# The last convolution by halves of two images, with its second convolution in two column tiles

### What is the reference?

```python
def conv_bn(x, w, scale, shift, pad, relu):
    y = lax.conv_general_dilated(x, w, (1, 1), [(pad, pad), (pad, pad)], dimension_numbers=DN)
    y = y * scale[None, :, None, None] + shift[None, :, None, None]
    return jax.nn.relu(y) if relu else y
xl = lax.cummax(conv_bn(x, w_l, s_l, o_l, 1, True), axis=3, reverse=True)
xr = lax.cummax(conv_bn(x, w_r, s_r, o_r, 1, True), axis=3)
xt = lax.cummax(conv_bn(x, w_t, s_t, o_t, 1, True), axis=2, reverse=True)
xb = lax.cummax(conv_bn(x, w_b, s_b, o_b, 1, True), axis=2)
x1 = conv_bn(xl + xr + xb + xt, w2, s2, o2, 1, False)     # 32 -> 64 channels, 3x3
x2 = conv_bn(x, w1, s1, o1, 0, False)                     # 64 -> 64 channels, 1x1
return jax.nn.relu(x1 + x2)                               # added to the residual x
```

### What was edited?

It reorders the padded copies so that an image's two copies stand together, and lets TensorE start a half's branches after that half's four copies. The 1x1 convolution moves behind the branches and runs in two column tiles. Each half's 16 passes are shared: ACT does branches 0 and 1 (no ReLU, since the scan starts from 0), VectorE branches 2 and 3, in both directions, and the scan is done by halves. The second convolution takes an even image in columns 0 to 63 and an odd one in columns 64 to 127, by halves. Its scale, its shift (added to that of `x2` beforehand) and `x2` come in with one VectorE pass; four transposes and four VectorE passes, which take the ReLU too, add the result to `X`. The scales are loaded to both halves of the partitions, one transfer more.

```diff
@@ -122 @@
-        for low in range(2):
-            for b in range(B):
+        for b in range(B):
+            for low in range(2):
                 src = m.PS[0:C, b // 2, (b % 2) * N:(b % 2 + 1) * N].rearrange("c (h w) -> c h w", h=HH)
                 a.copy(padded[low * C:(low + 1) * C, b, 1 - low:1 - low + HH, 1:1 + WW], src).then_inc(m.sem("norm_pad"), 1)
 
@@ -1851 @@
-        so4, so = sb("so4", [P, 2]), sb("so", [C, 4])
+        so4, so = sb("so4", [P, 2]), sb("so", [P, 4])
-        x2 = sb("x2", [C, T])
+        x2, y = sb("x2", [P, HALF]), sb("y", [P, HALF])
-        nw = 6
+        nw = 7
@@ -1869 @@
+        image = lambda buf, br, b: order(buf, br, b, 1).rearrange("p b h w -> p (b h) w")
+        inner = lambda br, b: pp[MID * br:MID * (br + 1), b, 1:1 + HH, 1:1 + WW]
+        branch = lambda br, h, b: m.PS[MID * br:MID * (br + 1), 2 + h, b * N:(b + 1) * N].rearrange("p (h w) -> p h w", h=HH)
+        turns = [[(br, b) for br in two for b in range(2)] for two in ((0, 1), (2, 3))]
+
         @block.sync
         def _(sp):
-            for dst, src in ((w4, "l3_w4"), (w2, "l3_w2"), (w1, "l3_w1"), (so4, "l3_so4"), (so, "l3_so"), (keep, "keep")):
+            for dst, src in ((w4, "l3_w4"), (w2, "l3_w2"), (w1, "l3_w1"), (so4, "l3_so4"), (keep, "keep")):
                 sp.dma_start(dst[:], w[src]).then_inc(S("w"), 16)
+            for odd in range(2):
+                sp.dma_start(so[odd * C:(odd + 1) * C, :], w["l3_so"]).then_inc(S("w"), 16)
 
         @block.gpsimd
         def _(g):
@@ -1883 @@
         @block.tensor
         def _(t):
             norm_tensor(t, m)
-            t.wait_ge(m.sem("norm_pad"), 2 * B * (m.pads + 1))
             t.wait_ge(S("w"), 16 * nw)
             for h in range(2):
-                t.matmul(m.PS[0:C, 4 + h, :], w1[:], m.XT[0:C, h * HALF:(h + 1) * HALF], start=True, stop=True)
-            for h in range(2):
+                t.wait_ge(m.sem("norm_pad"), 2 * B * m.pads + B * (h + 1))
                 for j, (dy, dx) in enumerate(PAIRS):
                     last = t.matmul(m.PS[:, 2 + h, :], w4[:, j, :], xp[:, 2 * h:2 * h + 2, dy:dy + HH, dx:dx + WW],
                                     start=(j == 0), stop=(j == len(PAIRS) - 1))
                 last.then_inc(S("branch"), 1)
             codes.most_tensor(t)
-            t.wait_ge(S("pp"), 4)
-            for j, (dy, dx) in enumerate(TAPS):
-                for h in range(2):
-                    last = t.matmul(m.PS[0:C, h, :], w2[:, j, :], pp[:, 2 * h:2 * h + 2, dy:dy + HH, dx:dx + WW], start=(j == 0), stop=(j == 8))
-            last.then_inc(S("x1"), 1)
-            back_tensor(t, m)
+            for h in range(2):
+                for odd in range(2):
+                    rows, b = slice(odd * C, (odd + 1) * C), 2 * h + odd
+                    last = t.matmul(m.PS[rows, 4, h * N:(h + 1) * N], w1[:], m.XT[0:C, b * N:(b + 1) * N],
+                                    start=True, stop=True, tile_position=(0, odd * C))
+            last.then_inc(S("x2_ps"), 1)
+            for h in range(2):
+                t.wait_ge(S("pp"), 8 * (h + 1))
+                for j, (dy, dx) in enumerate(TAPS):
+                    for odd in range(2):
+                        rows, b = slice(odd * C, (odd + 1) * C), 2 * h + odd
+                        last = t.matmul(m.PS[rows, h, 0:N], w2[:, j, :], pp[:, b, dy:dy + HH, dx:dx + WW],
+                                        start=(j == 0), stop=(j == 8), tile_position=(0, odd * C))
+                last.then_inc(S("x1"), 1)
+            for h in range(2):
+                t.wait_ge(S("y"), h + 1)
+                for k in range(2):
+                    last = t.transpose(m.PS[:, 5 - 2 * h, k * P:(k + 1) * P], y[:, (2 * h + k) * P:(2 * h + k + 1) * P], m.ident[:])
+                last.then_inc(S("y_back"), 1)
 
         @block.scalar
         def _(a):
@@ -1906 @@
             a.wait_ge(S("w"), 16 * nw)
             for h in range(2):
                 a.wait_ge(S("branch"), h + 1)
-                for br in range(4):
+                for br, b in turns[0]:
                     r = slice(MID * br, MID * (br + 1))
-                    for b in range(2):
-                        a.activation(order(seq, br, 2 * h + b, 1).rearrange("p b h w -> p (b h) w"),
-                                     m.PS[r, 2 + h, b * N:(b + 1) * N].rearrange("p (h w) -> p h w", h=HH),
-                                     ACT.Relu, bias=so4[r, 1:2], scale=so4[r, 0:1]).then_inc(S("seq"), 1)
-            for h in range(2):
-                a.activation(x2[:, h * HALF:(h + 1) * HALF], m.PS[0:C, 4 + h, :], ACT.Identity, bias=so[:, 3:4], scale=so[:, 2:3]).then_inc(S("x2"), 1)
-            a.wait_ge(S("x1"), 1)
-            for h in range(2):
-                a.activation(m.Y[:, h * HALF:(h + 1) * HALF], m.PS[0:C, h, :], ACT.Identity, bias=so[:, 1:2], scale=so[:, 0:1]).then_inc(S("x2"), 1)
+                    a.activation(image(seq, br, 2 * h + b), branch(br, h, b), ACT.Identity, bias=so4[r, 1:2], scale=so4[r, 0:1]).then_inc(S("seq"), 1)
+                if h == 1:
+                    a.wait_ge(S("x2_ps"), 1)
+                    a.activation(x2[:], m.PS[:, 4, :], ACT.Identity, bias=so[:, 3:4], scale=so[:, 2:3]).then_inc(S("x2"), 1)
+                a.wait_ge(S("pp_zero"), 1)
+                a.wait_ge(S("top"), h + 1)
+                for br, b in turns[0]:
+                    a.copy(inner(br, 2 * h + b), image(top, br, 2 * h + b)).then_inc(S("pp"), 1)
 
         @block.vector
         def _(v):
@@ -1924 @@
             norm_vector(v, m, 1e-6)
             codes.first_vector(v)
             v.wait_ge(S("w"), 16 * nw)
-            v.wait_ge(S("seq"), 16)
-
-            do(v.tensor_tensor_scan(top[:], keep[:], seq[:], 0.0, ALU.mult, ALU.max))
-            v.wait_ge(S("pp_zero"), 1)
-            for br in range(4):
-                r = slice(MID * br, MID * (br + 1))
-                for b in range(B):
-                    ins = v.tensor_copy(pp[r, b, 1:1 + HH, 1:1 + WW], order(top, br, b, 1).rearrange("p b h w -> p (b h) w"))
-                    ins.then_inc(S("pp"), 1) if b == B - 1 else do(ins)
+            do(v.tensor_tensor(so[:, 3:4], so[:, 1:2], so[:, 3:4], ALU.add))
+            for h in range(2):
+                half = slice(h * HALF, (h + 1) * HALF)
+                v.wait_ge(S("branch"), h + 1)
+                for br, b in turns[1]:
+                    r = slice(MID * br, MID * (br + 1))
+                    do(v.tensor_scalar(image(seq, br, 2 * h + b), branch(br, h, b), so4[r, 0:1], so4[r, 1:2], ALU.mult, ALU.add))
+                v.wait_ge(S("seq"), 4 * (h + 1))
+
+                v.tensor_tensor_scan(top[:, half], keep[:, half], seq[:, half], 0.0, ALU.mult, ALU.max).then_inc(S("top"), 1)
+                v.wait_ge(S("top"), h + 1)
+                v.wait_ge(S("pp_zero"), 1)
+                for br, b in turns[1]:
+                    v.tensor_copy(inner(br, 2 * h + b), image(top, br, 2 * h + b)).then_inc(S("pp"), 1)
             codes.rounds_vector(v)
-            v.wait_ge(S("x2"), 4)
-            do(v.tensor_tensor(m.Y[:], m.Y[:], x2[:], ALU.add))
-            v.tensor_scalar(m.Y[:], m.Y[:], 0.0, None, ALU.max).then_inc(m.sem("y_ready"), 1)
-            back_vector(v, m)
+            v.wait_ge(S("x2"), 1)
+            for h in range(2):
+                cols = slice(h * N, (h + 1) * N)
+                v.wait_ge(S("x1"), h + 1)
+                v.scalar_tensor_tensor(out=y[:, cols], in0=m.PS[:, h, 0:N], scalar=so[:, 0:1], in1=x2[:, cols],
+                                       op0=ALU.mult, op1=ALU.add).then_inc(S("y"), 1)
+            for h in range(2):
+                v.wait_ge(S("y_back"), h + 1)
+                for k in range(2):
+                    x = m.X[:, 4 * h + k:4 * h + k + 3:2, :]
+                    back = m.PS[:, 5 - 2 * h, k * P:(k + 1) * P].rearrange("p (o c) -> p o c", o=2)
+                    do(v.scalar_tensor_tensor(out=x, in0=back, scalar=0.0, in1=x, op0=ALU.max, op1=ALU.add))
     m.norms += 1
-    m.backs += 1
     m.pads += 1
```

### Where does the old version spend its time?

How to read it: one execution, slowest core, us unless ns; L and a number is a source line. 1 busy time by engine, 2 the same in 40 slices (tenths; PEclk the granted TensorE clock), 3 DMA queues, 4 the chain that set the end, 5 groups by cost and what they waited for, 6 DMA issues and landing times. The chain is left out here.

```text
span 949.4 us, 9082 instructions
## 1 busy us (share of the span) xinstructions
PE 680.6 (72%) x2720; PEld 427.7 (45%) x2720; DVE 558.7 (59%) x1295; ACT 423.2 (45%) x672; POOL 246.4 (26%) x182
## 2 busy tenths in 40 slices
PE   5553899999579654696756499965768675597870
PEld 3442677777357232344425489842223441271120
DVE  1974767777453533234535977352145669769965
ACT  3004678787354242536733131024068442069940
POOL 5991577887410101005814000000000000000000
PEclk9999999999679867797676775557879955559995
DMA  3430000000040100200005000010000000000000
GB/s 107 120 86 1 1 1 1 1 1 1 21 72 0 38 0 13 58 1 0 1 0 157 1 1 1 0 53 0 0 14 1 1 15 0 0 1 0 0 0 11
DMA packets 16151, 18.48 MB, mean 19 GB/s; under 512 B 10826, under 2 KB 11915, under 8 KB 15592
## 3 DMA queue, kind: packets, MB, share of 16 engines
q1 hardware_dynamic: 16104, 17.92, 7.3%
HBM read 17.02 MB, written 0.26 MB: 18 GB/s over the span
## 5 line engine op out<-in xcount | busy, mean ns | idle before, releaser
L608 POOL TENSOR_TENSOR l0f_hid_lo<-l0f_hid,l0f_hid_hi 114x512 fp32r<-114x512 f32 (+1 forms) x75 | 98.0, 1314 | 54.7 <-ACT l0f_hid_hi L690 53.8
L786 DVE TENSOR_TENSOR l0f_hid<-l0f_silu,PS 114x512 f32<-114x512 f32 x96 | 65.6, 686 | 42.3 <-ACT l0f_silu L707 41.1
L644 PE MATMUL PS<-l0f_xs,l0w_hi 128*114 128x512 f32 x192 | 78.8, 411 | 0.0
L644 PE MATMUL PS<-l0f_xs,l0w_lo 128*114 128x512 f32 x192 | 77.7, 405 | 0.0
L707 ACT ACTIVATE l0f_silu<-PS 114x512 f32<-114x512 f32 x96 | 57.6, 600 | 31.6 <-PE PS L644 30.6
L2234 PE MATMUL PS<-l3f_ring,l3f_slots 128*32 128x512 f32 x128 | 54.6, 637 | 13.3 <-DVE l3f_ring L2344 13.3
L690 ACT CAST l0f_hid_hi<-l0f_hid 114x512 fp32r<-114x512 f32 x96 | 59.1, 615 | 2.4 <-DVE l0f_hid L786 1.8
L1254 POOL TENSOR_TENSOR l2c_den<-l2c_far,l2c_den 128x1024 f32<-128x1024 f32 x16 | 37.5, 2363 | 62.6 <-ACT l2c_den L1406 62.5
L1581 PEld LDWEIGHTS PS<-l2f_w,l2f_hid 128*128 128x128 f32 x256 | 44.0, 246 | 17.9 <-ACT l2f_hid L1619 13.5
L1581 PE MATMUL PS<-l2f_w,l2f_hid 128*128 128x64 f32 x256 | 41.9, 323 | 13.5 <-ACT l2f_hid L1619 13.0
L136 PE MATMUL PS<-ident,Xn 128*64 128x128 f32 x64 | 14.4, 402 | 50.3 <-DVE Xn L111 50.3
(11 more groups left out here) (541 smaller groups left out, 1531.9 us busy)
## 6 DMA issues: line engine op xcount, KB each, us to landing
l0w_raw<-in_l_w SPq DMA_DIRECT2D x32, 170.5 KB, 3.2
l3k_edge<-in_edges SPq DMA_DIRECT2D x2, 1024.0 KB, 9.4
l2c_wqkv<-in_l_wqkv SPq DMA_DIRECT2D x1, 1152.0 KB
l0w_w<-in_l_w SPq DMA_DIRECT2D x8, 142.5 KB
l2f_raw<-in_l_w SPq DMA_DIRECT2D x2, 512.0 KB
l1c_pos_w<-in_l_pos_w SPq DMA_DIRECT2D x1, 784.0 KB, 4.9
l1c_vrow<-l1c_vimg SPq DMA_DIRECT2D x7, 88.0 KB, 3.6
l1f_raw<-in_l_w SPq DMA_DIRECT2D x2, 256.0 KB
```

The costliest lines, as they stand in the source:

```text
L608: g.tensor_tensor(hid_lo[0:k, q % HIDS, :], hid[0:k, q % HIDS, :], hid_hi[0:k, q % HIDS, :], ALU.subtract).then_inc(S("low_pool"), 1)
L644: last = t.matmul(m.PS[0:k, (one, two)[z], :], half[:, e, z, a:a + k], xs[:, h * HALF:(h + 1) * HALF], start=(half is ew.hi), stop=(half i ...
L786: v.tensor_tensor(hid[0:k, at % HIDS, :], silu[0:k, at % RING0, :], m.PS[0:k, two, :], ALU.mult).then_inc(S("free"), 1)
```

### How long did it take before?

| | us |
|---|---|
| median of three runs (lowest, highest) | 961.41 (951.66, 964.45) |
| the profiled execution, its time | 951.24 |
| its span, first to last instruction | 949.4 |
| TensorE busy, share of span | 680.6, 72% |
| VectorE busy | 558.7, 59% |
| ACT busy | 423.2, 45% |
| POOL busy | 246.4, 26% |
| mean granted TensorE clock | 0.794 of full speed |

### Did it help?

Faster: a run takes 2.9% less time than it did.

The changed kernel takes 932.38 us (median of four runs, 928.87 to 935.85), the kernel before, run beside it, 962.57 us (951.66 to 964.45): **ratio 0.9707, 95% interval 0.9645 to 0.9769**. Forecast were 930 us and 28.3 us less. The profiled execution took 935.47 us with a span of 933.6 and a mean granted clock of 0.787; TensorE is busy for 680.3 us (73%), VectorE 562.6 (60%), ACT 419.9 (45%).

What follows compares the result with a forecast made beforehand. Bound: a relay of ACT, VectorE and TensorE waiting in turn, nothing hidden. 4.3 us saved before S plus 24.0 behind it make 28.3 off an average of 957.2, so 930 us; range 921 to 939, with four rivals 918 to 943.

Steps and rivals of the forecast that it cites:

- The forecast's case: Whole kernel: the engines' relay around the second convolution breaks up, 28.3 us less, 930 us; chance 0.80.
- S: End of the last branch matmul in the changed stage, forecast at 648.4 us; later steps are counted from it.
- signs named for a wrong forecast: Record pairs 0.4 us apart, VectorE passes over 0.7 us, TensorE idle before the second half, or stage shortened but span not.
- the signs of a right one: Branches 0.8 us earlier; convolution in two spans of about 4 us, no gap over 1 us, full clock; stage 28 us shorter.
- Branches: Branch matmuls before the second convolution: 12.97 us from first full-width matmul to end, clock rising 4.8 us after start.
- The passes: Each half's passes, scan and copies: 5.1 us; slow VectorE passes (2.7 for four) would delay images to S + 5.8, 0.3 off.
- Tiles in series: Rival, second convolution: neighbouring column tiles wait for each other, 15.1 us replace 8.1, time 936; chance 0.05.
- a drain at each change: Rival, second convolution: alternating tiles drain at every change, 54.7 us at half clock instead of 8.1, time 975; chance 0.02.
- The loads do not stand bare: Denies a second-convolution rival: two 137 ns weight loads per pair not overlapped, convolution 17.9 us, time 939; chance 0.02.
- The rival with images at S + 8: Halves do not interleave: half-1 images late, TensorE idles 2.5 us, convolution up to 12 us, time 935; chance 0.04.
- a different clock at its start is worth 1.3 either way: Next stage's first block: 5.17 us at half clock against 3.90 at full, so 1.3 gained or lost.
- The rival by which ten microseconds go back: Next stage: clock stays low through all eight blocks, 1.27 us each, 10 of the 28 lost, time 940; chance 0.07.

### Why was the prediction right?

The forecast's case came about: the relay broke up as said. That the sum met the stage to 0.1 us (28.2 measured, 28.3 said) is partly luck. Two of its terms were mis-sized and cancelled: 5.0 us were gained up to S, where 4.3 were forecast, and 23.2 behind it, where 24.0 were. Two of the signs named for a wrong forecast did appear, VectorE's passes over 0.7 us and a TensorE idle before the second half; the gap stayed under the 1 us that the signs of a right one allowed, and cost no clock.

- *Start of the branches.* 7.89 us after the stage's first instruction forecast (635.4 less 627.51), 7.86 measured. The copies for the third convolution's stage cost 0.2 where I counted nothing; the wait for its transfer shrank from 5.5 to 4.9 and covered the rest.
- *Branches: the term that was too large.* 12.97 forecast, 12.32 measured. The clock rose 3.6 us after their first matmul, not 4.8: 0.65 gained, within the bounds given.
- *The passes: the term that was too small.* I put VectorE's passes at 1.8 for four, beside ACT's 2.0. They took 2.96: 0.71 each, above my upper end of 0.68, which I had taken from ACT's. The nearest row had neither transposed writing (0.18) nor two per-partition operands (0.12 together). The copies were shorter than said (1.35 and 1.45 for 1.6), the scan as said (1.23 for 1.2). A half's chain is thus 5.76 (652.84 to 658.60), not 5.1, and the second half queues behind the first on VectorE until 658.44, so the delay counts twice, which the bound "0.3 off" for slow passes had left out: images at S + 6.4 instead of S + 5.1. That is the gap of 0.87, and the stage's end at S + 12.3 instead of 11.4.
- *Second convolution.* 4.11 a half for 4.05; a pair takes 0.228 on average for 0.224 of line 1098. It starts at S + 1.43 for 1.5. Tiles in series and a drain at each change are refuted (single file, as in the run with the taps image by image, stands at 0.216 a record). The loads do not stand bare either: 72 of 136 ns run under pairs 0.228 apart. Here too the trace disagrees with the sentence of the Trainium skill (TensorE: Matmul & The Clock Gate, Part 3: Packing small matmuls) that a load overlaps running matmuls only where its row group differs.
- *Interleaving.* The rival with images at S + 8 and an idle TensorE of 2.5 us came only in small: S + 6.4 and 0.87, at full clock.
- *Tail.* 1.75 for 1.8.
- *Next stage.* Of "a different clock at its start is worth 1.3 either way" the bad side came: its first block takes 6.21 instead of 5.17. The forecast had read the block of 5.17 as one at half clock; its granted clock was 0.69 (695.99 to 701.09), and that of the block of 6.21 was 0.57 (678.02 to 684.17). So 1.27 was too low a price for half clock: the block of 6.21 costs 2.3 more than one at full clock. The rival by which ten microseconds go back is refuted all the same; the second block runs in 3.90.
- *What the prediction did not see* is how far two executions drift ahead of the stage, 10 us here. It had allowed for single runs that differ by 13 us, and it was right to make its level from all four times rather than from the profiled one.

### What carries over to other kernels?

A relay of three engines over a whole tensor is shortened by giving each engine half of each step and each step half of the data; what then decides is the slowest half step, so price it with its access order and its operands, from a row that has both. Column tiles gain most when neighbours in the instruction list use different tiles; here that order alone was worth 5.1 us of 13.3. Compare two traces by the stage, measured from its own first instruction, before asking where a difference of spans comes from.

### What did the runs show of the hardware that I had not expected?

- At 556 to 566 us TensorE is busy 10.00 of 10.00 us and its granted clock stays at 0.50; in the kernel before the same lines had 1.00 from 552.4 to 562.6, as busy (10.20 of 10.20). What decides between them stays open.
- Tiles that are not alternated still overlap a little: in single file at 0.216 the 72 records would take 15.7 us, and they took 13.34, some 3.7 records less at each of three changes of tile.
